# Conv-attention-MoE block on one core: a transpose and its copy moved later in the step, the first norm's statistics moved earlier, four row buffers

## The edit

TensorE's transpose of the split maxima of image t-4 moves from near the head of step t to behind the transposes of the first norm's columns and the second maxima product; as it writes `W[2]` after the rank products now, it waits until VectorE has read them (`route`, ROUTE - 3, which is the `slot` operation). ScalarE's copy to `mrow` moves from the end of the step before to behind the first norm, ahead of the second norm and of the copy to `xnT`. VectorE takes the first norm's statistics ahead of the last of its eight maxima. GpSimd computes the first norm's root ahead of the split of the maxima. The `rows` buffers become four, so their waits reach four images back, and ScalarE no longer waits for `gate_ok`.

```diff
--- before.py
+++ after.py
@@ -30,6 +30,7 @@
 LN_EPS = 1e-5
 SCALE = 0.25
 RING = 3
+ROW_RING = 4
 STACK = 6 * HD
 QROWS = STACK + 3
 LOADS = 6
@@ -241,7 +242,7 @@
         ve2 = [sb(f"ve2{p}", [P, TPB]) for p in range(2)]
         rs2 = [sb(f"rs2{p}", [P, TPB]) for p in range(2)]
         nb2 = [sb(f"nb2{p}", [P, TPB]) for p in range(2)]
-        rows = [sb(f"rows{p}", [P, 2, TPB, ROW]) for p in range(2)]
+        rows = [sb(f"rows{p}", [P, 2, TPB, ROW]) for p in range(ROW_RING)]
         x2T = [sb(f"x2T{p}", [P, N]) for p in range(2)]
 
         lg = [sb(f"lg{p}", [P, TPB, E]) for p in range(2)]
@@ -362,7 +363,7 @@
             mrow_ld ex_mm ex_ok pv_mm oT_ok rden_ok onrm_ok ao_ok wo_mm t2_ok bn2 agg2 nm2_ok ve2_ok
             rs2_ok nb2_ok tn2_ok t3_mm x2T_ok rt_mm lg_ok z_cum ones_ok w_ld fold_ld0 fold_ld1 fold_ld2 fold_ld3 fold_ld4 fold_ld5 fold_ld6 fold_ld7 bgv_ld bgvT_mm bgvT_ok
             fold_mm A_ok fbias_mm brow_ok browT_mm bias_ok route lexp_ok rank_mm copy_ok tag_ok gate_ok
-            row_st0 row_st1 cend_ok cnt_mm cnt_ok tab tab_ok pad_st pad2_st slot_ld0 slot_ld1
+            row_st0 row_st1 row_st2 row_st3 cend_ok cnt_mm cnt_ok tab tab_ok pad_st pad2_st slot_ld0 slot_ld1
             slot_ld2 slot_ld3 slot_ld4 slot_ld5 slot_ld6 slot_ld7 slot_ld8 slot_ld9 slot_ld10 slot_ld11 xT_mm xT_ok Ae_ok gate_mm val_mm sg_ok gT_ok
             y_mm yb_ok ys_ok b2_ld res_st0 res_st1 res_st2 res_st3 sum fin_mm fin_ok out_st
             y_ld0 y_ld1 y_ld2 y_ld3""".split()
@@ -375,10 +376,10 @@
                 n_e = eng.value_load(cnt_i[0:1, e:e + 1], min_val=0, max_val=TOK)
                 eng.dma_start(slots[bass.ds(n_e + e * SLOTS, PAIR), :], pad[e]).then_inc(s[pad_ok], 16)
 
-        def rows_sent(eng, b, q):
-
-            if not isinstance(b, int) or b >= 0:
-                eng.wait_ge(s[f"row_st{q}"], TOP * TPB * ((b - q) * 8 + 16))
+        def rows_sent(eng, b):
+
+            if b >= 0:
+                eng.wait_ge(s[f"row_st{b % ROW_RING}"], 16 * TOP * TPB * (b // ROW_RING + 1))
 
         block = ctx.enter_context(nc.Block())
 
@@ -469,8 +470,8 @@
             sp.wait_ge(s["vk_mm"], B)
             sp.wait_ge(s["pad_st"], 16 * (E // 2 + 1))
             sp.wait_ge(s["pad2_st"], 16 * (E // 2))
-            for p in range(2):
-                sp.wait_ge(s[f"row_st{p}"], 16 * 4 * B // 2)
+            for p in range(ROW_RING):
+                sp.wait_ge(s[f"row_st{p}"], 16 * TOP * TPB * B // ROW_RING)
             sp.wait_ge(s["tab_ok"], 2)
 
             sp.wait_ge(s["onrm_ok"], B)
@@ -533,7 +534,8 @@
                 for k in range(TPB):
                     pool.indirect_dma_start(
                         out=slots, out_offset=bass.IndirectOffsetOnAxis(ap=dest[q][:, n, k:k + 1], axis=0),
-                        in_=rows[q][:, n, k, :], in_offset=None).then_inc(s[f"row_st{q}"], 16)
+                        in_=rows[b % ROW_RING][:, n, k, :], in_offset=None
+                        ).then_inc(s[f"row_st{b % ROW_RING}"], 16)
 
             def lo_parts(b, q):
                 done(pool, s["mid_ok"], b + 1)
@@ -561,6 +563,9 @@
                     lo_parts(t - 1, o)
                 if live(t - 7):
                     scatter_rows(t - 7, o, 1)
+                b, q = t, p
+                if front(b):
+                    root(b, q, nm1, ve1, rs1, nb1, "nm1_ok", "ve1_ok", "rs1_ok", "nb1_ok", "tn1_ok")
                 b, q = t - 3, o
                 if live(b):
 
@@ -577,9 +582,6 @@
                                        ALU.subtract).then_inc(s["mp2"], 1)
                 if t == LAST_GROUP:
                     group_roots(*GN[3], 3)
-                b, q = t, p
-                if front(b):
-                    root(b, q, nm1, ve1, rs1, nb1, "nm1_ok", "ve1_ok", "rs1_ok", "nb1_ok", "tn1_ok")
                 b, q = t - 5, o
                 if live(b):
                     root(b, q, nm2, ve2, rs2, nb2, "nm2_ok", "ve2_ok", "rs2_ok", "nb2_ok", "tn2_ok")
@@ -692,11 +694,15 @@
                     first_norm(t - 1, o)
                 if t == RAMP - 1:
                     folded(0)
+                b, q = t - 4, p
+                if live(b):
+                    done(act, s["mT_mm"], b + 1)
+                    done(act, s["mrow_ld"], b - 1, 48)
+                    act.copy(mrow[q][:], W[2][0:3 * H * TPB, 0:P // 2].bitcast(BF16)).then_inc(s["mT_ok"], 1)
                 b, q = t - 6, p
                 if live(b):
-                    rows_sent(act, b - 2, q)
-                    done(act, s["gate_ok"], b - 1)
-                    layer_norm(b, q, rs2, nb2, rows2[q], "nb2_ok", "tn2_ok", "t3_mm")
+                    rows_sent(act, b - ROW_RING)
+                    layer_norm(b, q, rs2, nb2, rows2[b % ROW_RING], "nb2_ok", "tn2_ok", "t3_mm")
                 if live(t - 1):
                     normed_columns(t - 1, o)
                 if front(t):
@@ -717,8 +723,9 @@
                 if live(b):
 
                     done(act, s["tn2_ok"], b + 1, TPB)
-                    act.copy(rows[q][:, 1, :, 0:C], rows[q][:, 0, :, 0:C]).then_inc(s["copy_ok"], 1)
-                    act.copy(rows[q][:, :, :, C + 1].bitcast(U32), tgt[:, :, bass.ds(TPB * b, TPB)]).then_inc(s["tag_ok"], 1)
+                    r = rows[b % ROW_RING]
+                    act.copy(r[:, 1, :, 0:C], r[:, 0, :, 0:C]).then_inc(s["copy_ok"], 1)
+                    act.copy(r[:, :, :, C + 1].bitcast(U32), tgt[:, :, bass.ds(TPB * b, TPB)]).then_inc(s["tag_ok"], 1)
                 if live(t - 1):
                     mid_parts(t - 1, o)
                 b, q = t - 4, p
@@ -759,11 +766,6 @@
                     norm_plus_x(t + 1, o)
                 if t == RAMP - 1:
                     folded(1)
-                b, q = t - 3, o
-                if live(b):
-                    done(act, s["mT_mm"], b + 1)
-                    done(act, s["mrow_ld"], b - 1, 48)
-                    act.copy(mrow[q][:], W[2][0:3 * H * TPB, 0:P // 2].bitcast(BF16)).then_inc(s["mT_ok"], 1)
                 if t == B + 4:
                     folded(2)
                 if t == B + 5:
@@ -957,7 +959,7 @@
                 wait()
                 did(dve.tensor_tensor(cum[q][:, 1], cum[q][:, 0], mask[q][:, 0], ALU.add))
                 done(dve, s["copy_ok"], b + 1)
-                dve.tensor_copy(rows[q][:, :, :, C], gates[q][:].rearrange("p c k o -> p c (k o)")
+                dve.tensor_copy(rows[b % ROW_RING][:, :, :, C], gates[q][:].rearrange("p c k o -> p c (k o)")
                                 ).then_inc(s["gate_ok"], 1)
                 assert n[0] == ROUTE - 4
                 yield
@@ -970,7 +972,7 @@
                 done(dve, s["route"], b, ROUTE, ROUTE - 3)
                 for c in range(2):
                     dve.tensor_tensor(pickd[q][:, c], onehot[q][:, c], slot[q][:], ALU.mult).then_inc(s["route"], 1)
-                rows_sent(dve, b - 2, q)
+                rows_sent(dve, b - 2)
                 done(dve, s["route"], b, ROUTE, ROUTE - 1)
                 with nc.allow_low_precision(reason="slots are whole numbers, summed in float32"):
                     dve.tensor_reduce(dest[q][:].rearrange("p c k -> p (c k)"),
@@ -1106,9 +1108,9 @@
                                       ALU.add).then_inc(s["t2_ok"], 1)
                 maximum(6)
                 next(route, None)
-                maximum(7)
                 if front(t):
                     first_stats(t, p, route)
+                maximum(7)
                 b, q = t - 5, o
                 if live(b):
                     stats(b, q, st2, ag2, ve2, nm2, "t2_ok", "bn2", "agg2", "ve2_ok", "nm2_ok", "nb2_ok", route)
@@ -1405,12 +1407,6 @@
                     pe.wait_ge(s["idb_ok"], 2)
                     pe.wait_ge(s["A_ok"], 2)
                     pe.wait_ge(s["awo_ld"], 16 * 8)
-                b, q = t - 4, p
-                if live(b):
-
-                    done_after(pe, (s["c_ld"], 16), (s["mp2"], b + 1), (s["T_ok"], t), (s["v_ok"], t - 1))
-                    pe.transpose(W[2][0:3 * H * TPB, 0:P // 2].bitcast(BF16),
-                                 mparts[q][:].rearrange("p a r -> p (a r)"), idb[:]).then_inc(s["mT_mm"], 1)
                 if live(t - 5):
                     weigh(t - 5, o, 1)
                 b, q = t - 7, o
@@ -1418,7 +1414,7 @@
 
                     done(pe, s["route"], b, ROUTE, ROUTE - 4)
                     done(pe, s["T_ok"], t)
-                    done(pe, s["mT_ok"], t - 3)
+                    done(pe, s["mT_ok"], t - 4)
                     pe.matmul(W[2][:, 0:TPB * E], tri[:], mask[q][:].rearrange("p k e -> p (k e)"),
                               start=True, stop=False)
                     pe.matmul(W[2][:, 0:TPB * E], ones[:], cum[q][:].rearrange("p k e -> p (k e)"),
@@ -1427,6 +1423,13 @@
                     done(pe, s["t2_ok"], t - 5)
                     normed_columns(t - 1, o)
                 maxima(1)
+                b, q = t - 4, p
+                if live(b):
+
```

(6 more changed lines are left out.)

## The program it belongs to

```python
x = x + _L0_conv_ref(_gn(x), ...)          # group norm, then linear attention over channels; x is (16, 128, 16, 16)
t = _to_tokens(x)                          # 16 images x 256 tokens x 128
t = t + _L1_attn_ref(_ln_t(t), Wq, Wk, Wv, Wo)
t = t + _L1_ffn_ref(_ln_t(t), ...)         # 8 experts, top 2
x = _from_tokens(t, x)

def _L1_attn_ref(x, Wq, Wk, Wv, Wo):       # 8 heads of 16 
    ...
    attn = softmax(q @ k^T / 4); return (attn @ v) @ Wo.T

def _moe_forward(x, ...):
    topk_p, topk_i = jax.lax.top_k(softmax(x @ router_w + router_b), 2)
    ...                                    # each token's row goes to its two experts
```

## Where the time went without the edit

| | before |
|---|---|
| median of 3 runs | 444.8 us (444.16 to 445.92) |
| profiled execution, its own time | 444.5 us |
| its span | 442.7 us |
| PE busy | 367.2 us (83%) |
| DVE busy | 288.0 us (65%) |
| ACT busy | 262.2 us (59%) |
| POOL busy | 213.5 us (48%) |

### One profiled run, no edit

The page is one execution under the profiler, slowest core; times in us unless marked ns, Lnnn a source line. Parts: engine busy times, 40 slices in busy tenths (PEclk is TensorE's granted clock), DMA queues, the critical chain, the costliest instruction groups (busy, mean ns, idle before and its releaser), DMA issues.

```text
span 442.7 us, 9475 instructions
## 1 busy us (share of the span) xinstructions
PE 367.2 (83%) x2624; PEld 260.2 (59%) x2624; DVE 288.0 (65%) x1075; ACT 262.2 (59%) x662; POOL 213.5 (48%) x316
## 2 busy tenths in 40 slices
PE   3787898999999999988788885699888888989585
PEld 1453465565656665655343451487777667878485
DVE  4368697999999999999985564054444454454213
ACT  2364677899888888987655331354455545545203
POOL 1133134467666666676555443045555555655600
PEclk9999899999999999999987698699999999999969
DMA  8445576256674453456300004422222222211178
GB/s 267 122 107 144 161 189 158 71 161 180 191 213 110 120 168 100 105 135 191 98 27 25 25 28 120 121 61 80 79 84 73 74 76 86 79 43 43 41 277 299
DMA packets 43481, 52.38 MB, mean 118 GB/s; under 512 B 8339, under 2 KB 36019, under 8 KB 43283
## 3 DMA queue, kind: packets, MB, share of 16 engines
q1 hardware_dynamic: 38470, 41.08, 33.3%
q0 software_dynamic: 4544, 9.38, 6.4%
q10 hardware_dynamic: 416, 1.33, 1.0%
HBM read 33.80 MB, written 19.76 MB: 121 GB/s over the span
## 4 chain that ended last, share of the span: by engine, by line
PE 33%; ACT 18%; DVE 17%; issue 14%; DMA 7%; POOL 3%; ACTq 2%; another core or an unknown queue 2%; DVEq 1%; SPq 1%; POOLq 0%
ACT prob L623 4%; DVE gT_both L1208 4%; PE W L1579 3%; DVE mneg L987 3%; PE EX L1569 3%; ACT rest L829 3%; PE PV L1275 3%; DMA prob<-res 2%; PE MX L1253 2%; DVE yb L1216 2%; PE W L1569 2%; ACT tn L644 2%; PE W L1295 2%; PE W L1320 2%
## 5 line engine op out<-in xcount | busy, mean ns | idle before, releaser
L987 DVE TENSOR_REDUCE mneg<-MX 128x2 f32<-128x512 f32 x128 | 83.8, 676 | 5.5 <-PE MX L1253 5.1
L623 ACT ACTIVATE prob<-EX 128x512 f32<-128x512 f32 x128 | 71.0, 598 | 11.6 <-PE EX L1263 10.5
L534 POOL DMA_INDIRECT slots<-rows,dest x64 | 63.3, 989 | 22.1 <-issue 16.2
L1579 PE MATMUL W<-w2s,gT_both 128*128 x312 | 43.9, 284 | 15.0 <-DVE yb L1216 7.7
L1263 PE MATMUL EX<-qst,kst 99*128 99x256 bf16 x256 | 48.3, 285 | 8.9 <-ACT prob L623 7.2
L1253 PE MATMUL MX<-kst,qst 96*128 96x256 bf16 x256 | 49.7, 277 | 5.7 <-DVE mneg L987 4.6
L1579 PEld LDWEIGHTS W<-w2s,gT_both 128*128 128x128 f32 x312 | 38.2, 191 | 25.6 <-issue 25.1
L609 POOL DMA_INDIRECT res<-ys,xt_more x36 | 34.5, 958 | 26.6 <-ACT ys L838 13.7
L1569 PE MATMUL EX<-xT,Ae_both 128*128 128x256 f32 x156 | 41.0, 386 | 0.0
L1275 PE MATMUL PV<-prob,vaug 128*32 128x256 f32 x512 | 36.0, 401 | 3.2 <-ACT prob L623 2.2
L1263 PEld LDWEIGHTS EX<-qst,kst 99*128 99x128 bf16 x256 | 20.8, 100 | 28.9 <-ACT prob L623 15.9
(11 more groups left out here) (214 smaller groups left out, 815.0 us busy)
## 6 DMA issues: line engine op xcount, KB each, us to landing
qk_parts<-parts SPq DMA_DIRECT2D x16, 384.0 KB
qst<-qk_parts SPq DMA_DIRECT2D x16, 192.0 KB
kst<-qk_parts SPq DMA_DIRECT2D x16, 192.0 KB
xt_more<-slots SPq DMA_DIRECT2D x18, 130.0 KB, 2.0
qst<-qk_parts SPq DMA_DIRECT2D x16, 128.0 KB
kst<-qk_parts SPq DMA_DIRECT2D x16, 128.0 KB
X<-res SPq DMA_DIRECT2D x4, 512.0 KB, 7.3
prob<-res SPq DMA_DIRECT2D x4, 512.0 KB, 8.8
```

The lines of the kernel that those rows point to most:

```text
L534: pool.indirect_dma_start(out=slots, out_offset=bass.IndirectOffsetOnAxis(ap=dest[q][:, n, k:k + 1], axis=0), in_=rows[q][:, n, k, :], in_ ...
L623: act.activation(prob[:, h, :, :], EX[h % 2][:], ACT.Exp, scale=SCALE).then_inc(s["ex_ok"], 1)
L987: dve.tensor_reduce(mneg[p][:, 2 * pair:2 * pair + 2, k], MX[c % 2][:], AX.X, ALU.max, negate=True).then_inc(s["mx_ok"], 1)
L1579: mm = pe.matmul(y_b[q][:, u, :], gT[q][:, k, u * P:(u + 1) * P], w2s[:, bass.ds(e, 1), k, :].rearrange("p o c -> p (o c)"), start=(k == 0 ...
```

## Expected

The prediction took nearly full VectorE (12.12 of 12.70 us a step) as the bound: 444.8 us, plus 9 for ten steps at 0.9, minus 1 from other steps, gives 453 us, range 446 to 457.

## Timing with the edit

Change in run time: +1.3%.

The changed kernel takes 450.06 us (median of 10 runs, 447.47 to 451.75) against 444.02 us of the kernel before (10 runs, 441.97 to 446.69): the ratio is 1.0131, with a 95% interval of 1.0097 to 1.0165. It is 6.0 us slower. The profiled execution took 451.22 us, its span is 449.4 us.

A forecast was written before the change was run, and what follows sets the result against it.

The forecast's parts named there:

- The direction: Whole kernel: slower, 453 us; chance 0.80 of slower by over 0.5%.
- the strongest way to the other side: Image pipeline: delay absorbed, earlier first norm closes VectorE's 0.58 us gaps; some 5 us saved, 439.5 us; faster chance 0.12.
- The chain up to the copy to xnT: After rank read: transpose 0.24, mrow copy 0.25, second norm's rows 0.88, handing over 0.1 us; xnT copy starts 1.1 us later.
- the term of 0.9 us of idle time a step on VectorE: VectorE ahead of the remainder: the 1.1 us delay, with 0.2 us slack, leaves about 0.9 us idle each step.
- The 0.2 us between the cast and the remainder: Slack on VectorE: cast ends at 189.76, remainder starts at 189.99, so 0.2 us of the delay is absorbed.
- VectorE's way round: VectorE from the remainder to the next rank read: filled as before, so it absorbs none of the delay.
- The gate: Moved transpose may not start before VectorE has read the ranks, a read ending at 187.07 and expected no earlier.
- the steps that lack the rank read or the first norm: Image pipeline outside steps 7 to 16: forecast said steps without either give back perhaps 1 us.
- its ten: Steps 7 to 16, having both rank read and first norm: 0.9 us each, 9 us in all.

## Looking back

### Why the prediction was right in its direction and wrong in its sum

The forecast was 453 us, slower, within 446 to 457. The main cause of the measured 6.0 us (444.02 to 450.06 us) is the moved transpose and copy in the three last steps of the image pipeline that have them, steps 17 to 19, where no first norm is left (the full steps are 7 to 15). With those three put back to their old places, and all else as changed, the ratio to the kernel before fell from 1.0131 to 1.0020 (450.06 us on one occasion, 445.44 on another, with the kernel before at 444.02 and 444.28); the kernel before with the move in those three steps only was slower by the ratio 1.0078 (439.37 to 443.19 us, on another chip).

- **The direction held, for the reason of a new wait.** The prediction was that ScalarE would stand waiting behind the first norm for a transpose that comes later than before. ScalarE's idle time ahead of the copy to mrow is 18.9 us over 16 copies, about 1.03 us in a full step and 1.9 in each of the last three. The move without the other parts made the kernel 8.2 us slower (ratio 1.0194, interval 1.0107 to 1.0281); the other parts without the move 2.6 us (ratio 1.0059). So the strongest way to the other side, an earlier first norm that closes VectorE's gaps of 0.58 us a step, did not come about: with the move VectorE is busy for 12.09 us of a step of 13.1, and without it the copy to xnT starts 0.57 us behind the rank read instead of 0.50. (Ten such gaps are 5.8 us and would have given 439.0 us, where 439.5 was forecast for that case.)
- **The chain up to the copy to xnT was sized well.** It was to start 1.1 us later, and it starts 1.51 us behind the start of the rank read (VectorE's `slot` operation) where it was 0.50, so 1.01 us later.
- **The step that failed first is the term of 0.9 us of idle time a step on VectorE.** VectorE stood idle 5.4 us ahead of nine remainders (the subtraction behind the cast), 0.6 us each, and the full step grew by even less, from 12.7 to 13.1 us (4.2 us over nine). The way from the copy to xnT to the cast shrank from 1.76 to 1.57 us: before, the query/key products came behind other work of TensorE, the transpose of the second norm's rows (copy over at 187.76 us, products at 188.11), and of that slack of 0.35 us a net 0.2 took up part of the delay. In the kernel before:

```profile
187.89 0.38 PE L1440 MATMUL W<-cs,rows 128*128 128x128 f32 x2
188.11 0.60 PE L1320 MATMUL W<-xnT,cs 128*128 128x256 f32 x2
```

  The 0.2 us between the cast and the remainder was foreseen. The last 0.2 us lie in VectorE's way round: from the remainder to the next rank read it took 9.4 us instead of 9.6. The prediction took this way as rigid.
- **The gate was named too narrowly.** The prediction let the transpose wait for the rank read. In the changed kernel that read ended at 188.80 us, but TensorE was at the maxima product until 188.94 and took the transpose at 188.95. Its place in TensorE's order, behind the columns and that product, holds it as long as the read does. The Trainium skill, page "PSUM — Partial Sum Buffer", section "PSUM bank collisions raise a hardware error", has software order engines by bank and 32-partition quadrant and not by address. So columns of its own in the same bank would not free the transpose from the read; that was not tried, and no run here shows it.
- **The term that was missing is the last steps.** The prediction let the steps that lack the rank read or the first norm give back 1 us. Instead, from the rank read of step 16 to that of step 20 the time grew from 47.1 to 51.6 us, 0.7 us of it in step 16, which the forecast had counted among its ten, and 3.8 in steps 17 to 19. In all eight profiles this stretch goes by where the last three copies stand: 47.0 to 47.6 us with the old places (three kernels, besides 47.1 before), 51.7 to 52.5 us with the new ones (three kernels, besides 51.6). In these steps the copy comes 0.57 us behind the rank read instead of about 1.4 us ahead of it. The products for the exponentials start late by it: 3.86, 4.46 and 3.85 us behind the rank read in steps 17, 18 and 19 instead of 3.11, 3.11 and 1.84, and the steps are longer by 0.9, 1.3 and 1.6 us. Two paths of nearly the same length do this. In steps 17 and 18 the second norm's rows stand behind the waiting copy on ScalarE, and TensorE waits 0.81 us for them with work of its own ahead of the exponentials' products; in step 19 the chain goes through the three DMAs to the query rows, whose last lands in 1.60 us. With the second norm put ahead of the copy on ScalarE the first path is gone, and the products start no earlier than in the changed kernel, at 3.87, 4.39 and 3.85 us, now 1.1 to 1.3 us held by the DMAs in steps 18 and 19; the stretch stayed at 51.9 us. So the late DMAs alone hold the products as long as both paths do; whether ScalarE's wait alone would, is not shown.
- **The granted clock is a part of it and not its source.** In the changed kernel TensorE's granted clock was 0.86 and 0.74 in steps 17 and 18, before 1.00 and 0.85. In the four profiles with the old places one of the two steps is at 1.00 and the other at 0.85; in the four with the new ones both are at 0.74 to 0.87. But at the same clock the step is still longer: with the last three put back step 17 took 11.65 us at 0.85 against 12.18 at 0.86, and with the move alone step 18 took 12.61 us at 0.86 against 11.60 at 0.85 before.
- **A piece of 1.6 us in the trace goes with neither place.** From step 20 to step 22 nothing was moved. Some 80 products there took 2.5 us at a granted clock of 1.00 before and 4.0 us at 0.57 after. The kernel with the last three in their old places had the long form too (19.0 us for the stretch), and the one with the move alone the short one (17.5 us); each form is in four of the eight profiles, among them kernels with the old and with the new places.
- **So 453 us came near 450.06 by two misses that offset each other:** ten steps at 0.9 us make 9 us where the profiles show 4.9, and the last three steps cost 3.8 us in the profiles, 4.6 to 4.9 in the time, where 1 us was to come back. That they nearly offset each other is luck.

**What stays open.** The full steps are longer by 4.2 us over nine in the profile. Yet with the last steps put back, where the full steps still took 13.1 us, the kernel was only 1.2 us slower than before (ratio 1.0020, interval 0.9984 to 1.0057, so 2.5 us at most). With the second norm ahead as well the full steps were back at 12.5 to 12.8 us, but for two of 13.1, and the ratio was 1.0024 (0.9991 to 1.0057). On the other hand the earlier statistics and root and the four buffers, without the move, made nine full steps 2.7 us longer and the kernel 2.6 us slower. How much of the full steps' length reaches the time is thus not shown. The start may give some of it back: the first rank read comes at 82.6 to 83.5 us in the five profiles with the move in the full steps, and at 85.2, 84.9 and 83.3 us in the three without. With that counted, the kernel with the last steps put back has 1.8 us less at the start, 3.9 more in nine full steps and 0.5 more up to step 20, 2.6 us in all. But the starts at 83.3 and 85.2 us are of two kernels that are the same up to step 16, and one profile of each does not settle it; the unchanged expert half alone took from 176.5 to 178.8 us in five profiles.

### What to carry to other kernels

Ask of a moved step in a software pipeline what it does in the last steps of the pipeline too. There the other work has thinned out, and a path that had slack in the full steps can set the step: in a full step before, the last DMA of the copied rows was issued at about 186.8 us and took about 1.8 us to land, while the products that need it started at 191.0. Look for a second path of the same length before you call one of them the cause: taking ScalarE's wait away in the last steps left the DMAs to hold the same products. A wait put ahead of work that is ready costs an in-order engine the wait itself, but only what is left after the slack further down reaches the step: read each slack on the way (here 0.2 us in three places, of 1.0) before multiplying by the number of steps. Where a first estimate rests on one stretch, cut both spans at the same event in every step, and see in which steps the difference lies.

### What the runs showed of the hardware

Each of the three DMAs out of mrow landed in 1.7 to 2.5 us in the kernel before. Once, in the kernel with the second norm ahead of the copy, the last of the three needed 3.71 us, and that one step took 15.3 us instead of 12.7. The DMA engines were 0.92 busy in the last 1.05 us of the 3.71, but only 0.07 in the first 1.65, so that the traffic was the cause is not shown. In the same step TensorE stood without products for 1.4 us at a granted clock of 1.00, and from 152 to 155 us the clock was 0.70.

In the last steps the granted clock fell below 1.00 with every kernel. In steps 17 and 18 it was 1.00 and 0.85 in three kernels with the old places and 0.85 and 1.00 in the fourth; with the new places it was 0.86 and 0.74, 0.87 and 0.75, 0.74 and 0.86, or 0.86 in both. The Trainium skill, page "TensorE: Matmul & The Clock Gate", section "What's actually happening", calls the throttled state the default that activity releases; the traces agree so far as the clock stood at 1.00 in the full steps of the kernel before (TensorE busy for 11.7 of 12.7 us) and fell in the steps with less work. The agreement is not tight: in its step 17 the clock still stood at 1.00 with TensorE busy for 8.55 of 11.32 us, and in step 18 it was 0.85 with 9.25 of 11.60.
